# Graph network on one core: the first relation layer sums by key in transposed form, VectorE adds the carried total, the root term is stored transposed

## The chip, the cores and the metric

One core of one Trainium2 chip runs the whole program. The metric is device time in microseconds: 2306.49 us is the median of three runs of the kernel before (2306.41 to 2308.03).

## What is computed

Four graph layers follow one another over 50,000 nodes with 128 features, each with a residual and a layer norm: attention with 8 heads, two GCN convolutions, a 4-head GAT, and two relational convolutions (ten relations). Edges are grouped by destination key; sums over the edges of a destination are sums over runs of equal keys. The part that the change touches is the GAT's last stage and the first relational convolution:

```python
def _rgcn_layer(x, src, dst, edge_type, w_rel, root, bias):
    ...
    mean = (sums / jnp.maximum(cnt, 1.0)[:, None]).reshape(N, NUM_REL, -1)
    return jnp.einsum('nrd,rdo->no', mean, w_rel) + x @ root + bias
...
h = jax.nn.relu(_rgcn_layer(x, src, dst, edge_type, w_rel1, root1, b1))
return _rgcn_layer(h, src, dst, edge_type, w_rel2, root2, b2)
```

## The kernel before

The edges fill 98 tiles of 128 edges (T = 98). A *pass* is four tiles (UNROLL), the last one two. Every stage is a software pipeline written out by hand: in step k each engine works on tile k - lag, and within a step each engine's program order is the order of the code. Nothing reorders it, and engines meet only at semaphores.

`gat_rows` (1472 to 1667 us of the trace) finishes the GAT for the edge tiles, with slots of the dense node layers (`LastLayers`) dealt out between its steps. Per tile, TensorE sums by key (L1765 with the matrix `same` of equal keys, L1768 with `link`, which carries the total of the tile before), ScalarE reads the sum out (L1789), VectorE divides, adds and normalises (L1835 to L1844, L1227). Then the root term of the next layer is made tile by tile: transposition (L1774, lag 18), ScalarE copy (L1803, lag 19), product with `root1` (L1779, lag 20), and a VectorE addition of the bias (L1847, lag 21). SP stores it to `x_root` (L1859) at the end of a pass. ScalarE's `exponential` (L1222) for a pass waits for VectorE's last `rows_of` (L1227) of the pass before, and VectorE's next `rows_of` waits for it.

`relation_rows(hidden=True)` (1670 to 1985 us) is the first relational convolution. Per tile: GpSimd gathers 128 source rows (L829); TensorE transposes them (L1968) and multiplies them by ten relation matrices in three groups of two, four and four (L1960); ScalarE begins the weighted sum (L2006) and VectorE goes on with eight multiply-adds (L2048); GpSimd adds the two halves (L1925). Then TensorE sums by key (L1976, L1978), ScalarE reads out (L2019), VectorE adds the root term loaded from `x_root` (L2067), ScalarE applies Relu (L1999), TensorE transposes (L1989), ScalarE copies (L2024), TensorE multiplies by `root2c` (L1985) and VectorE adds to Y (L2057). GpSimd also adds a bias row (L1929). Hidden rows go to the table H through SP. `TileLoads` brings `same` (256 KB) and one row of marks of `link` (2 KB) per pass. GpSimd clears the three `link` buffers first, and SP waits for that.

`relation_rows(hidden=False)` (1985 to 2303 us) is the second convolution, from the same code. It also scatters its output rows by GpSimd (L1934).

Of the kernel before, what the change touches and what calls it, by code (L numbers as in the profile page):

```python
# [15 lines left out]
F = 128  # L16
# [157 lines left out]
def weight_memory(mem, W):  # L174

    for name, shape in (("ident", [F, F]), ("eps", [F, 1]), ("eps_squared", [F, 1]), ("Wsc", [F, F]), ("W1", [F, 2 * F]), ("W2c", [F, 2, F]),
                        ("root1", [F, F]), ("root2c", [F, F]), ("b_W1", [F, 2]), ("b_root1", [F, 1]),
                        ("bsc", [F, F]), ("b2c", [F, F]), ("b4c", [F, F]), ("one", [F, 1]), ("b_root1_rows", [F, F]),
                        ("Wq", [F, F]), ("Wkv", [F, 2, F]), ("bqk", [F, 2, F]), ("bv", [F, F]), ("Wgat_src", [F, F + GAT_HEADS]), ("w_dst", [F, GAT_HEADS])):
        W[name] = mem.sb(name, shape)  # L180
# [319 lines left out]
def prepare(nc, io, W, D, beside):  # L500
# [8 lines left out]
    with Phase(nc) as m:  # L509
# [27 lines left out]
            (W["b_root1_rows"][:, :], row_vector(io["L3_gnn_b1"])),  # L537
# [548 lines left out]
class TileLoads:  # L1086
# [4 lines left out]
    def __init__(self, nc, m, io, s, used, backwards=False):  # L1091
        self.io, self.s, self.used, self.backwards = io, s, used, backwards
# [12 lines left out]
    def load(self, sp, j):  # L1105
        n, tiles, count = j % LOADS, self.first(j), tiles_in(j)
        if j < LOADS:
            sp.wait_ge(self.s["link_cleared"], n + 1)
        wait(sp, self.s[self.used], UNROLL * (j - LOADS + 1))
        sp.dma_start(self.same_[n][:, 0:count, :], self.io["same"][:, tiles:tiles + count, :]).then_inc(self.s[f"tables_loaded{n}"], 16)  # L1110
        sp.dma_start(self.link_[n][self.slot:self.slot + 1, 0:count, :].rearrange("p t e -> p (t e)"),
                     self.marks[tiles:tiles + count, :].rearrange("(a t) e -> a (t e)", a=1)).then_inc(self.s[f"tables_loaded{n}"], 16)
# [608 lines left out]
def gat_rows(nc, io, W, D, beside):  # L1721
# [5 lines left out]
    with Phase(nc) as m:  # L1727
# [3 lines left out]
        x3T = [m.sb(f"x3T{u}", [F, F]) for u in range(2)]  # L1731
# [8 lines left out]
        with nc.Block() as block:  # L1740
# [15 lines left out]
            @block.tensor  # L1756
            def _(pe):
                def step(k):
                    if (t := at(k, 1)) is not None:
                        j, u, p = t // UNROLL, t % UNROLL, p_sum[t % 2]  # L1760
                        pe.wait_ge(s["weighted"], t + 1)
                        pe.wait_ge(s["joined"], j + 1)
                        loads.ready(pe, t)
                        wait(pe, s["whole_full"], t - 1)
                        last = nc.tensor.matmul(p[:, 0:width], loads.same(t), message[j % 2][:, u, :], start=True, stop=t == 0)  # L1765
                        if t > 0:
                            pe.wait_ge(s["whole_full"], t)
                            last = nc.tensor.matmul(p[:, 0:width], loads.link(t), whole[(t - 1) // UNROLL % 2][:, (t - 1) % UNROLL, :], start=False, stop=True)  # L1768
                        last.then_inc(s["summed"], 1)
                    if (t := at(k, 18)) is not None:  # L1770
                        v = t % 2
                        pe.wait_ge(s["normal_full"], t + 1)
                        wait(pe, s["x3T_full"], t - 1)
                        nc.tensor.transpose(p_T[v][:, 0:F], plane(D["Y"], t, 0, F), W["ident"][:, :]).then_inc(s["x3_transposed"], 1)  # L1774
                    if (t := at(k, 20)) is not None:
                        v = t % 2
                        pe.wait_ge(s["x3T_full"], t + 1)
                        wait(pe, s["root_full"], t - 1)
                        nc.tensor.matmul(p_root[v][:, 0:F], x3T[v][:, :], W["root1"][:, :], start=True, stop=True).then_inc(s["root_multiplied"], 1)  # L1779
                over_all_tiles(step, places, lambda i: beside.dense.pe(pe, i))  # L1780

            @block.scalar
            def _(act):
                def step(k):
# [14 lines left out]
                    if (t := at(k, 19)) is not None:  # L1799
                        v = t % 2  # L1800
                        act.wait_ge(s["x3_transposed"], t + 1)
                        wait(act, s["root_multiplied"], t - 1)
                        act.copy(x3T[v][:, :], p_T[v][:, 0:F]).then_inc(s["x3T_full"], 1)  # L1803
# [7 lines left out]
            def _(dve):  # L1811
                def step(k):
# [32 lines left out]
                    if (t := at(k, 21)) is not None:  # L1845
                        dve.wait_ge(s["root_multiplied"], t + 1)
                        nc.vector.tensor_tensor(plane(D["R"], t, 0, F), p_root[t % 2][:, 0:F], W["b_root1_rows"][:, :], ALU.add).then_inc(s["root_full"], 1)  # L1847
# [3 lines left out]
            def _(sp):  # L1851
                def step(k):
                    loads.step(sp, k)
                    if (t := at(k, 18)) is not None:
                        store_pass(sp, io["X3"], D["Y"], s["normal_full"], s["stored"], t)
                    if (t := at(k, 22)) is not None and ends_pass(t):
                        a = t // UNROLL * UNROLL
                        sp.wait_ge(s["root_full"], t + 1)
                        sp.dma_start(io["x_root"][:, a:t + 1, :], D["R"][:, a:t + 1, :]).then_inc(s["root_stored"], 16)  # L1859
# [6 lines left out]
def relation_rows(nc, io, W, D, table, w, hidden):  # L1866
# [7 lines left out]
    with Phase(nc) as m:  # L1874
# [13 lines left out]
        loads = TileLoads(nc, m, io, s, "summed")  # L1888
        if hidden:
            root = [m.sb(f"root{u}", [F, F]) for u in range(UNROLL)]  # L1890
            p_hT, p_out = m.pb("p_hT", [F, 512]), m.pb("p_out", [F, 512])
# [4 lines left out]
        with nc.Block() as block:  # L1896
# [18 lines left out]
            def _(pool):  # L1915
                m.clear_ended(pool)
                loads.clear(pool)
                for k in range(-3, STEPS):
# [7 lines left out]
                    if hidden:  # L1926
                        if (t := at(k, 1)) is not None:
                            y_ = plane(D["Y"], t, 0, F)
                            pool.tensor_tensor(y_, y_, W["b4c"][:, :], ALU.add).then_inc(s["y_biased"], 1)  # L1929
# [11 lines left out]
            def _(pe):  # L1941
# [21 lines left out]
                for k in range(STEPS):  # L1963
# [5 lines left out]
                    multiply(k, 1)  # L1969
                    if (t := at(k, 3)) is not None:  # L1970
# [3 lines left out]

                        wait(pe, s["whole_full"], t)
                        last = nc.tensor.matmul(p_sum[:, 0:F], loads.same(t), joined[v][:, :], start=True, stop=t == 0)  # L1976
                        if t > 0:
                            last = nc.tensor.matmul(p_sum[:, 0:F], loads.link(t), whole[1 - v][:, :], start=False, stop=True)  # L1978
                        last.then_inc(s["summed"], 1)
                    multiply(k, 2)  # L1980
# [5 lines left out]
                    if hidden and (t := at(k, 6)) is not None:  # L1986
                        pe.wait_ge(s["h_full"], t + 1)
                        wait(pe, s["hT_full"], t)
                        nc.tensor.transpose(p_hT[:, 0:F], plane(D["R"], t, 0, F), W["ident"][:, :]).then_inc(s["h_transposed"], 1)  # L1989

            @block.scalar
            def _(act):
                if not hidden:
                    act.preload_act_table_set("sqrt_and_others")
                for k in range(STEPS):
                    if hidden and (t := at(k, 5)) is not None:
                        v = t % 2
                        act.wait_ge(s["pre_full"], t + 1)
                        act.activation(plane(D["R"], t, 0, F), pre[v][:, :], ACT.Relu).then_inc(s["h_full"], 1)  # L1999
# [15 lines left out]
                    if (t := at(k, 3)) is not None:  # L2015
                        v = t % 2
                        act.wait_ge(s["summed"], t + 1)
                        wait(act, s["pre_full" if hidden else "y_full"], t - 1)
                        act.copy(whole[v][:, :], p_sum[:, 0:F]).then_inc(s["whole_full"], 1)  # L2019
                    if hidden and (t := at(k, 6)) is not None:  # L2020
                        v = t % 2
                        act.wait_ge(s["h_transposed"], t + 1)
                        wait(act, s["out_multiplied"], t - 1)
                        act.copy(hT[v][:, :], p_hT[:, 0:F]).then_inc(s["hT_full"], 1)  # L2024
# [8 lines left out]
            def _(dve):  # L2033
# [18 lines left out]
                for k in range(STEPS):  # L2052
                    if hidden and (t := at(k, 8)) is not None:
# [3 lines left out]
                        nc.vector.tensor_tensor(y_, p_out[:, 0:F], y_, ALU.add).then_inc(s["y_full"], 1)  # L2057
                    add_relations(k, 0, 4)
                    if not hidden and (j := last_of(k, 8)) is not None:
                        norm.invert(dve, j, UNROLL * (j - 1))  # L2060
                    if (t := at(k, 4)) is not None:
                        u, v = t % UNROLL, t % 2
                        dve.wait_ge(s["whole_full"], t + 1)
                        if hidden:
                            dve.wait_ge(s[f"root_loaded{u}"], 16 * (t // UNROLL + 1))
                            wait(dve, s["h_full"], t - 1)
                            nc.vector.tensor_tensor(pre[v][:, :], whole[v][:, :], root[u][:, :], ALU.add).then_inc(s["pre_full"], 1)  # L2067
                        else:
                            y = plane(D["Y"], t, 0, F)
                            nc.vector.tensor_tensor(y, whole[v][:, :], y, ALU.add).then_inc(s["y_full"], 1)  # L2070
# [91 lines left out]
```

## Time and profile before

| | before |
|---|---|
| median of three runs | 2306.49 us |
| the profiled execution | 2305.1 us |
| its span, first to last instruction | 2303.2 us |
| TensorE, VectorE, ScalarE, GpSimd busy | 88%, 80%, 61%, 60% |

Busy shares are means over stages with different limits; a stage is read by itself. A busy time counts an instruction from its start to its end, and the next one on an engine usually begins before that end. What an instruction occupies of an engine is therefore the time from its start to the next start, called its slot below.

### The profile page before, as it was taken

The numbers are of one execution on the slowest core, as the hardware profiler recorded it, in microseconds if no ns is written. First come the engines' busy times: TensorE is split into PE (matmuls) and PEld (weight loads), VectorE is DVE, ScalarE is ACT, GpSimd is POOL, SyncE is SP. The second block draws the span as 40 slices with busy tenths as digits, with TensorE's granted clock in tenths as the row PEclk, the third lists the DMA queues.
The fourth block names the chain that finished last, engine by engine and source line by source line (L and its number), as shares of the span: only waits on it lengthen the run. The fifth ranks groups of instructions, "written<-read, shape, count | busy, mean of one in ns | idle before, by whom it ended". The sixth has DMA issues, their size and how long they took to land. (4 is left out here: it accounts for less than half of the span.)

```text
span 2303.2 us, 49559 instructions
## 1 busy us (share of the span) xinstructions
PE 2019.1 (88%) x12267; PEld 1564.9 (68%) x12267; DVE 1851.9 (80%) x5917; ACT 1400.7 (61%) x4588; POOL 1383.5 (60%) x1681
## 2 busy tenths in 40 slices
PE   4999999999778849997788997677789999799995
PEld 4887788888656649996666996466556666455553
DVE  4777899999769958885775776699868888698885
ACT  2778777777656537775666885455434444355553
POOL 2554888887256755545885762333165656478886
PEclk9999999999889969998998998899889999899997
DMA  7676787777445445655885564455433333212221
GB/s 136 225 243 214 262 263 260 265 262 254 151 169 159 154 142 179 187 169 185 245 248 172 184 192 140 129 161 181 147 99 86 85 90 87 62 54 64 66 66 37
DMA packets 289322, 372.92 MB, mean 162 GB/s; under 512 B 58598, under 2 KB 142321, under 8 KB 289044
## 3 DMA queue, kind: packets, MB, share of 16 engines
q1 hardware_dynamic: 251426, 319.08, 43.4%
q0 software_dynamic: 25088, 50.17, 7.6%
q10 hardware_dynamic: 12530, 0.50, 0.4%
q8 instruction: 109, 1.79, 0.3%
q14 instruction: 169, 1.38, 0.2%
HBM read 165.12 MB, written 205.75 MB: 161 GB/s over the span
## 5 line engine op out<-in xcount | busy, mean ns | idle before, releaser
L2048 DVE SCALAR_TENSOR_TENSOR phase_added<-phase_p_w,relation,phase_added 128x128 f32<-128x128 f32 x1176 | 338.0, 344 | 10.8 <-PE phase_p_w L1960 7.9
L1960 PE MATMUL phase_p_w<-w_rel,phase_rowsT 128*128 128x512 f32 (+1 forms) x588 | 254.6, 526 | 0.4 <-ACT phase_rowsT L2014 0.4
L1960 PE MATMUL phase_p_w<-w_rel2c,phase_rowsT 128*128 128x512 f32 (+1 forms) x588 | 239.6, 526 | 0.4 <-ACT phase_rowsT L2014 0.4
L262 ACT ACTIVATE phase_sq<-phase_y 128x512 f32<-128x512 f32 x294 | 181.7, 633 | 92.4 <-DVE phase_y L395 88.9
L497 POOL TENSOR_TENSOR phase_o<-phase_y,phase_r 128x512 f32<-128x512 f32 x98 | 103.3, 1054 | 215.7 <-ACT phase_r L459 109.9
L829 POOL DMA_INDIRECT phase_rows<-X,src_row x196 | 187.2, 955 | 62.4 <-PE phase_p_T L1644 39.7
L829 POOL DMA_INDIRECT phase_rows<-H,src_row x196 | 190.2, 970 | 55.0 <-issue 41.4
L325 PEld LDWEIGHTS phase_p_h<-W2c,phase_g 128*128 128x128 f32 x1568 | 197.2, 203 | 35.2 <-issue 35.2
L325 PE MATMUL phase_p_h<-W2c,phase_g 128*128 128x128 f32 x1568 | 204.5, 287 | 13.9 <-DVE phase_y L386 13.9
L332 PE MATMUL phase_p_g<-phase_x1T,W 128*128 128x512 f32 x392 | 205.7, 607 | 3.5 <-ACT phase_x1T L272 2.2
L408 POOL TENSOR_TENSOR phase_x<-phase_y,phase_r 128x512 f32<-128x512 f32 x98 | 104.6, 1067 | 173.1 <-DVE phase_r L288 172.2
L283 DVE TENSOR_REDUCE phase_ss<-phase_sq 128x4 f32<-128x512 f32 x294 | 198.7, 676 | 10.5 <-ACT phase_sq L262 9.2
L2048 DVE SCALAR_TENSOR_TENSOR phase_added<-phase_p_w,relation,phase_begun 128x128 f32<-128x128 f32 x392 | 119.5, 347 | 85.2 <-PE phase_p_w L1960 84.3
L1925 POOL TENSOR_TENSOR phase_joined<-phase_added 128x128 f32<-128x128 f32 x196 | 90.7, 463 | 130.5 <-DVE phase_added L2048 128.9
L2006 ACT ACTIVATE phase_begun<-phase_p_w,relation 128x128 f32<-128x128 f32 x392 | 122.4, 363 | 72.3 <-PE phase_p_w L1960 71.1
L277 ACT ACTIVATE phase_g<-phase_p_g,b_W 128x512 f32<-128x512 f32 x196 | 133.1, 679 | 48.4 <-PE phase_p_g L332 48.3
L1976 PEld LDWEIGHTS phase_p_sum<-phase_joined,phase_same 128*128 128x128 f32 x392 | 68.1, 189 | 118.0 <-POOL phase_joined L1925 62.6
L256 PEld LDWEIGHTS phase_p_y<-Wsc,phase_xT 128*128 128x128 f32 x784 | 106.4, 198 | 60.5 <-issue 58.6
L448 PE MATMUL phase_p_hT<-phase_x3T,root 128*128 128x512 f32 x196 | 113.9, 665 | 31.2 <-DVE phase_y L491 31.0
L350 ACT ACTIVATE phase_x<-phase_y,phase_r 128x128 f32<-128x128 f32 x392 | 136.3, 401 | 6.6 <-PEq L848 6.6
L1960 PEld LDWEIGHTS phase_p_w<-w_rel2c,phase_rowsT 128*128 128x128 f32 x588 | 97.8, 193 | 56.2 <-issue 48.4
L2019 ACT COPY phase_whole<-phase_p_sum 128x128 f32<-128x128 f32 x196 | 52.0, 265 | 137.4 <-PE phase_p_sum L1978 136.5
(273 smaller groups left out, 6314.8 us busy)
## 6 DMA issues: line engine op xcount, KB each, us to landing
H<-phase_h SPq DMA_DIRECT2D x196, 256.0 KB, 3.2
X<-phase_x SPq DMA_DIRECT2D x196, 256.0 KB, 4.1
phase_same<-same_keys SPq DMA_DIRECT2D x168, 256.0 KB
phase_xT<-in_x_columns SPq DMA_DIRECT2D x98, 256.0 KB
Z<-phase_x SPq DMA_DIRECT2D x98, 256.0 KB, 2.4
phase_x<-X SPq DMA_DIRECT2D x98, 256.0 KB
out<-phase_o SPq DMA_DIRECT2D x98, 256.0 KB
H<-R SPq DMA_DIRECT2D x48, 256.0 KB, 2.5
```

The lines of the kernel that those rows point to most:

```text
L256: last = self.nc.tensor.matmul(self.P[bank][:, t, :], self.buf(lhsT, g)[:, t, :], self.W[weight][:, :], start=True, stop=True)
L262: act.activation(self.buf(dst, g)[:, :, :], self.buf(src, g)[:, :, :], ACT.Square).then_inc(self.S[dst], 1)
L277: act.activation(self.buf(dst, g)[:, :, :], self.P[bank][:, :, :], ACT.Relu, bias=bias).then_inc(self.S[dst], 1)
L283: self.nc.vector.tensor_reduce(self.buf(dst, g)[:, :], self.buf(src, g)[:, :, :], AX.X, ALU.add).then_inc(self.S[dst], 1)
L325: last = self.nc.tensor.matmul(self.P["p_h2"][:, t, :], self.buf(f"g{k}", g)[:, t, :], self.W["W2c"][:, k, :], start=(k == 0), stop=(k == 1))
L332: self.nc.tensor.matmul(self.P[f"p_g{k}"][:, :, :], self.W["W1"][:, k * F:(k + 1) * F], self.buf("x1T", g)[:, :, :], start=True, stop=True ...
L350: act.activation(self.buf("x2", g)[:, t, :], self.buf("y2", g)[:, t, :], ACT.Copy, scale=self.buf("r2", g)[:, t:t + 1]).then_inc(self.S["x ...
L448: self.nc.tensor.matmul(self.P["p_hT"][:, :, :], self.W["root1"][:, :], self.buf("x3T", g)[:, :, :], start=True, stop=True).then_inc(self. ...
L829: pool.indirect_dma_start(out=out[t % GATHERS][:, :], out_offset=None, in_=table, in_offset=bass.IndirectOffsetOnAxis(ap=index, axis=0)).t ...
L1960: nc.tensor.matmul(p_w[(PARTS * (t % UNROLL) + n) % BANKS][:, 0:b - a, :], rowsT[v][:, :], w[:, a:b, :], start=True, stop=True).then_inc(s ...
L2006: act.activation(begun[v][:, r, :], p_w[PARTS * (t % UNROLL) % BANKS][:, r, :], ACT.Copy, scale=plane(D["relation"], t, PAIR + r, PAIR + r ...
L2048: nc.vector.scalar_tensor_tensor(out=added[v][r % 2][:, :], in0=p_w[(PARTS * (t % UNROLL) + n) % BANKS][:, r % RG, :], scalar=plane(D["rel ...
```

## The change

In `gat_rows` the transpositions of a pass go into one bank of four tiles. One ScalarE copy, one product (with `root1` as the stationary operand, so that the root term comes out transposed) and one ScalarE Identity with a bias per partition follow per pass; VectorE's 98 bias additions are gone. In the first relation layer the sum by key is made transposed, with `joined` as the stationary operand. The carried total is no longer a TensorE product: the marks are loaded spread over all partitions (256 KB per pass), and VectorE makes `marks x last column of the total before + sum` as its second instruction of a step. That takes the place of ScalarE's read-out; GpSimd adds the root term, and Relu writes the transposed hidden rows directly. They are transposed back only for the table H. TensorE's sum stands after the last product group of its step, not between the second and the third. The second relation layer keeps its code.

```diff
-    (W["b_root1_rows"][:, :], row_vector(io["L3_gnn_b1"])),
...
 class TileLoads: def load(self, sp, j):
-        if j < LOADS:
+        if j < LOADS and not self.spread:
             sp.wait_ge(self.s["link_cleared"], n + 1)
...
+        if self.spread:
+            marks = self.marks[tiles:tiles + count, :].rearrange("t e -> (t e)")
+            sp.dma_start(self.link_[n][:, 0:count, :].rearrange("p t e -> p (t e)"), row_vector(marks))...
+        else:  # as before, one row
...
 gat_rows, tensor:
+   if (t := at(k, 18)) is not None:
+       wait(pe, s["x3T_full"], j - 1)
+       nc.tensor.transpose(p_T[j % 2][:, u * F:(u + 1) * F], plane(D["Y"], t, 0, F), W["ident"][:, :])
+   if (t := at(k, 20)) is not None and ends_pass(t):
+       nc.tensor.matmul(p_root[j % 2][:, 0:(b - a) * F], W["root1"][:, :], x3T[j % 2][:, 0:b - a, :], ...)
 gat_rows, scalar:
+   if (t := at(k, 21)) is not None and ends_pass(t):
+       act.activation(D["R"][:, a:b, :]..., p_root[j % 2][:, 0:(b - a) * F], ACT.Identity, bias=W["b_root1"][:, :])
+   if (t := at(k, 19)) is not None and ends_pass(t):
+       act.copy(x3T[j % 2][:, 0:b - a, :]..., p_T[j % 2][:, 0:(b - a) * F])
 gat_rows, vector:
-   if (t := at(k, 21)) is not None:
-       nc.vector.tensor_tensor(plane(D["R"], t, 0, F), p_root[t % 2][:, 0:F], W["b_root1_rows"][:, :], ALU.add)
...
 relation_rows:
+   loads = TileLoads(nc, m, io, s, "whole_full" if hidden else "summed", spread=hidden)
 relation_rows, gpsimd:
-   loads.clear(pool)
+   if not hidden:
+       loads.clear(pool)
+   if (t := at(k, 5)) is not None:       # hidden only, between the joined and the bias additions
+       pool.wait_ge(s["whole_full"], t + 1)
+       pool.wait_ge(s[f"root_loaded{u}"], 16 * (t // UNROLL + 1))
+       wait(pool, s["hT_full"], t - 1)
+       pool.tensor_tensor(pre[v][:, :], whole[v][:, :], root[u][:, :], ALU.add)
 relation_rows, tensor (hidden):
     multiply(k, 1)
+    multiply(k, 2)
     if (t := at(k, 3)) is not None:
+        wait(pe, s["whole_full"], t)
+        nc.tensor.matmul(p_sum[:, 0:F], joined[v][:, :], loads.same(t), start=True, stop=True)
-        last = nc.tensor.matmul(p_sum[:, 0:F], loads.link(t), whole[1 - v][:, :], start=False, stop=True)
-    multiply(k, 2)
     if (t := at(k, 7)) is not None:
         nc.tensor.matmul(p_out[:, 0:F], hT[v][:, :], W["root2c"][:, :], start=True, stop=True)
+        nc.tensor.transpose(p_h[:, 0:F], hT[v][:, :], W["ident"][:, :])
 relation_rows, scalar (hidden):
+   at(k, 6): act.activation(hT[v][:, :], pre[v][:, :], ACT.Relu)
-   at(k, 3): act.copy(whole[v][:, :], p_sum[:, 0:F])
-   at(k, 6): act.copy(hT[v][:, :], p_hT[:, 0:F])
+   at(k, 8): act.copy(plane(D["R"], t, 0, F), p_h[:, 0:F])
 relation_rows, vector (hidden), after the addition to Y and ahead of add_relations(k, 0, 4):
+   if (t := at(k, 4)) is not None:
+       dve.wait_ge(s["summed"], t + 1); loads.ready(dve, t); wait(dve, s["whole_full"], t); wait(dve, s["pre_full"], t - 1)
+       nc.vector.scalar_tensor_tensor(out=whole[v][:, :], in0=loads.link(t), scalar=whole[1 - v][:, F - 1:F], in1=p_sum[:, 0:F],
+                                      op0=ALU.mult, op1=ALU.add)
-       nc.vector.tensor_tensor(pre[v][:, :], whole[v][:, :], root[u][:, :], ALU.add)
```

## Rows read from the trace of the kernel before

**Rows 1.** The page, busy time of the whole span: us, share, instructions.
```profile
PE 2019.1 (88%) x12267; PEld 1564.9 (68%) x12267; DVE 1851.9 (80%) x5917; ACT 1400.7 (61%) x4588; POOL 1383.5 (60%) x1681
```
**Rows 2.** Busy time by stretch, columns: length, PE, PEld, DVE, ACT, POOL, granted clock, DMA.
```profile
1500.00:1600.00 100.00, 77.08 (x532) 63.55 (x532) 95.75 (x328) 56.95 (x213) 33.47 (x63) 1.00 0.55 172
1680.00:1970.00 290.00, 290.00 (x1319) 187.87 (x1318) 250.37 (x951) 139.93 (x567) 170.64 (x283) 1.00 0.29 82
2100.00:2200.00 100.00, 99.88 (x375) 53.18 (x374) 87.74 (x323) 51.66 (x187) 83.06 (x103) 1.00 0.23 66
```
**Rows 3.** Timeline, TensorE, one tile of the first relation layer: start, length.
```profile
1799.15 0.27 PE L1968 MATMUL phase_p_T<-ident,phase_rows 128*128 128x128 f32 x1
...
1800.12 0.39 PE L1976 MATMUL phase_p_sum<-phase_joined,phase_same 128*128 128x128 f32 x2
1800.34 0.39 PE L1978 MATMUL phase_p_sum<-phase_whole,phase_link 128*128 128x128 f32 x2
1800.57 1.02 PE L1960 MATMUL phase_p_w<-w_rel,phase_rowsT 128*128 128x512 f32 x2
...
1802.19 0.27 PE L1968 MATMUL phase_p_T<-ident,phase_rows 128*128 128x128 f32 x1
```
**Rows 4.** Timeline, VectorE, the same tile; in brackets idle time before and its releaser.
```profile
1799.63 0.28 DVE L2057 TENSOR_TENSOR Y<-phase_p_out,Y 128x128 f32<-128x128 f32 x1
1800.33 0.61 DVE L2048 SCALAR_TENSOR_TENSOR phase_added<-phase_p_w,relation,phase_begun 128x128 f32<-128x128 f32 x2 [0.41 <-PE phase_p_w L1960]
...
1801.37 0.28 DVE L2067 TENSOR_TENSOR phase_pre<-phase_whole,phase_root 128x128 f32<-128x128 f32 x1
1801.63 1.13 DVE L2048 SCALAR_TENSOR_TENSOR phase_added<-phase_p_w,relation,phase_added 128x128 f32<-128x128 f32 x4
```
**Rows 5.** Timeline, GpSimd, the same tile.
```profile
1799.80 0.45 POOL L1925 TENSOR_TENSOR phase_joined<-phase_added 128x128 f32<-128x128 f32 x1 [1.06 <-DVE phase_added L2048]
1800.21 0.45 POOL L1929 TENSOR_TENSOR Y<-Y,b4c 128x128 f32<-128x128 f32 x1
1800.81 0.96 POOL L829 DMA_INDIRECT phase_rows<-X,src_row  x1
```
**Rows 6.** Timeline, GpSimd, two tiles of the second relation layer.
```profile
2182.26 0.96 POOL L829 DMA_INDIRECT phase_rows<-H,src_row  x1 [0.30 <-ACT Y L2030]
...
2185.21 0.97 POOL L829 DMA_INDIRECT phase_rows<-H,src_row  x1 [0.30 <-issue]
```
**Rows 7.** VectorE groups, 1500 to 1600 us: count, busy, mean ns, idle before.
```profile
L1227 DVE TENSOR_SCALAR Y<-Y,phase_norm_moments_kept,phase_norm_inverse 128x128 f32<-128x128 f32 x55 | 20.1, 366 | 2.6 <-ACT phase_norm_inverse L1222 2.6
L1847 DVE TENSOR_TENSOR R<-phase_p_root,b_root_rows 128x128 f32<-128x128 f32 x54 | 14.7, 273 | 0.0
```
**Rows 8.** Timeline, VectorE, GAT stage.
```profile
1542.28 0.27 DVE L1847 TENSOR_TENSOR R<-phase_p_root,b_root_rows 128x128 f32<-128x128 f32 x1
1542.47 0.34 DVE L1227 TENSOR_SCALAR Y<-Y,phase_norm_moments_kept,phase_norm_inverse 128x128 f32<-128x128 f32 x1
...
1543.91 1.53 DVE L1823 SCALAR_TENSOR_TENSOR Y<-phase_grown,Y 128x512 f32<-128x512 f32 x1
```
**Rows 9.** ScalarE groups, 1500 to 1600 us.
```profile
L1803 ACT COPY phase_x3T<-phase_p_T 128x128 f32<-128x128 f32 x55 | 14.4, 263 | 9.9 <-PE phase_p_root L1779 8.5
...
L277 ACT ACTIVATE phase_hT<-phase_p_hT,b_root 128x512 f32<-128x512 f32 x8 | 5.4, 672 | 0.0
```
**Rows 10.** Timeline, start of the first relation layer.
```profile
1669.64 0.38 SPq L1901 DMA_DIRECT2D w_rel<-in_L_gnn_w_rel  x1
...
1670.18 1.45 POOL L1099 MEMSET phase_link<- 128x512 f32 x3 [3.69 <-POOLq L1740]
...
1677.42 0.45 PE L1968 MATMUL phase_p_T<-ident,phase_rows 128*128 128x128 f32 x1 [12.60 <-DMA phase_rows<-X,src_row]
```
**Rows 11.** The loads of L856, a row vector spread over 128 partitions, 256 KB each.
```profile
DMA to landing us min/median/max: 4.3/4.8/5.2
```

More of the change, by code:

```diff
@@ L1730, in gat_rows @@
         mean = m.sb("mean_h", [F, UNROLL, F])
-        x3T = [m.sb(f"x3T{u}", [F, F]) for u in range(2)]
+        x3T = four("x3T", F)
         inverse = m.sb("inverse", [F, UNROLL, H4])
@@ L1973, in _ @@
                         loads.ready(pe, t)
[L1975 to L1980 removed]
+                        if hidden:
+                            wait(pe, s["whole_full"], t)
+                            nc.tensor.matmul(p_sum[:, 0:F], joined[v][:, :], loads.same(t), start=True, stop=True).then_inc(s["summed"], 1)
+                        else:
+                            wait(pe, s["whole_full"], t)
+                            last = nc.tensor.matmul(p_sum[:, 0:F], loads.same(t), joined[v][:, :], start=True, stop=t == 0)
+                            if t > 0:
+                                last = nc.tensor.matmul(p_sum[:, 0:F], loads.link(t), whole[1 - v][:, :], start=False, stop=True)
+                            last.then_inc(s["summed"], 1)
+                    if not hidden:
+                        multiply(k, 2)
                     if hidden and (t := at(k, 7)) is not None:
@@ L2057, in _ @@
                         nc.vector.tensor_tensor(y_, p_out[:, 0:F], y_, ALU.add).then_inc(s["y_full"], 1)
+                    if hidden and (t := at(k, 4)) is not None:
+                        v = t % 2
+                        dve.wait_ge(s["summed"], t + 1)
+                        loads.ready(dve, t)
+                        wait(dve, s["whole_full"], t)
+                        wait(dve, s["pre_full"], t - 1)
+                        p = p_sum[:, 0:F]
+                        if t == 0:
+                            nc.vector.tensor_copy(whole[v][:, :], p).then_inc(s["whole_full"], 1)
+                        else:
+                            nc.vector.scalar_tensor_tensor(out=whole[v][:, :], in0=loads.link(t), scalar=whole[1 - v][:, F - 1:F], in1=p,
+                                                           op0=ALU.mult, op1=ALU.add).then_inc(s["whole_full"], 1)
                     add_relations(k, 0, 4)
@@ L2060, in _ @@
                         norm.invert(dve, j, UNROLL * (j - 1))
-                    if (t := at(k, 4)) is not None:
-                        u, v = t % UNROLL, t % 2
+                    if not hidden and (t := at(k, 4)) is not None:
+                        v = t % 2
                         dve.wait_ge(s["whole_full"], t + 1)
[L2064 to L2070, printed above, removed]
+                        y = plane(D["Y"], t, 0, F)
+                        nc.vector.tensor_tensor(y, whole[v][:, :], y, ALU.add).then_inc(s["y_full"], 1)
                     if not hidden and (j := last_of(k, 6)) is not None:
```

68 lines of the change are left out of this document (34 added, 34 removed).

## The prediction

> **What bounds the kernel now.** The page's busy times come first: TensorE 88%, VectorE 80% [rows 1]. These are means, so the table by stretch comes next. In it the two touched stages have different limits. In the GAT's last stage VectorE is busy 95.75 of 100 us, with TensorE at 77 [rows 2]; in the first relation layer TensorE is busy 290 of 290 us and VectorE 250 [rows 2]. The second relation layer is not edited.
>
> The timeline of one tile shows what the relation layer's step consists of. The same transposition starts at 1799.15 and at 1802.19, so a step takes 3.04 us, and TensorE's instructions stand end to end [rows 3]. VectorE in the same step waits 0.41 us for TensorE's product [rows 4]; what it must do takes 3.04 - 0.41 = 2.63 us. GpSimd waits 1.06 us for VectorE [rows 5], so its work takes 3.04 - 1.06 = 1.98 us. In the GAT stage the group list shows 55 tiles in 100 us [rows 7], that is 1.82 us per tile and 7.3 us per pass of four. VectorE is idle there for little else than ScalarE's inverse deviation, 2.6 us in 100 [rows 7].
>
> **The change part by part.**
>
> *Relation layer, TensorE.* The product with `link` goes. Its slot is from 1800.34 to the next start at 1800.57, 0.23 us [rows 3]. The sum with `same` stays with its operands exchanged, 128 columns either way, slot 0.22 us [rows 3]; moving it behind the third product group changes no length. Transposition and product of the hidden rows keep their sizes. So TensorE's step falls to 3.04 - 0.23 = 2.81 us, and over 97 tiles (the first has no carried total) that is 97 x 0.23 = 22.3 us if TensorE stays the bound. It does if the others fit into 2.81 us:
>
> - VectorE loses L2067, slot 1801.37 to 1801.63 = 0.26 us [rows 4], and gains a multiply-add with one operand in PSUM and one in SBUF. The nearest row is L2048, four in 1.13 us, 0.28 each with the pipeline's tail [rows 4]. Its bounds are 0.26 and the 0.35 that single rows of that group last at most (an estimate from 0.61 for two [rows 4], less one slot of 0.26). I take 0.28: 2.65 us of 2.81, and 2.72 at worst. The new instruction waits for the sum of TensorE's step before, done while VectorE still works on its eight multiply-adds, so it ends no wait late. Queued behind it are those eight; they wait for the second product group anyway (the 0.41 us [rows 4]), and that slack shrinks to about 0.16.
> - GpSimd gains an addition of 128x128 from SBUF, like L1925 and L1929, which start 0.41 us apart and last 0.45 [rows 5]. Its work becomes 1.98 + 0.45 = 2.43 us. The upper bound takes the 1.28 us that a gather occupies when GpSimd runs without a pause (0.30 idle + 0.97 [rows 6]): three additions of 0.45 and 1.28 make 2.63. Both fit. Behind the new addition stand the bias addition and the gather for a tile four steps ahead; nobody waits for them within the step.
> - ScalarE loses a read-out and keeps the rest: 140 of 290 us busy before [rows 2], fewer after.
> - The marks come as 256 KB per pass in place of 2 KB. The nearest row is L856, the same spreading of a row vector, 4.8 us to landing [rows 11]. A pass takes 4 x 2.81 = 11.2 us and loads are issued a pass and more ahead, so it is hidden; without that cover it would cost up to 4.8 us per pass.
>
> TensorE waits for `whole` of the tile before ahead of each sum. VectorE makes it in the same step some 0.7 us earlier than the sum's new place at the step's end (an estimate from the slots: VectorE's eight end about 0.95 us into TensorE's next step, then L2057 and the new instruction, 1.5 in all; the sum starts at 2.26). This wait costs nothing, and 0.1 to 0.3 us a tile if VectorE ran that much later. I take 22 us, bounds 13 (a step of 2.90) and 24.
>
> *GAT stage.* VectorE loses 98 bias additions. They last 273 ns [rows 7] but overlap with the next; the slot is 1542.28 to 1542.47, 0.19 us [rows 8]. So 98 x 0.19 = 18.6 us, and 98 x 0.273 = 26.8 as upper bound. TensorE's columns stay the same, in fewer instructions. ScalarE loses four copies of 263 ns [rows 9] per pass and gains a copy of four tiles and an Identity with bias of four tiles. The nearest row for the latter is L277, 672 ns [rows 9]; the copy has no bias, so 0.6 to 0.67. The net is +0.2 us per pass of 7.3, on an engine busy 57 of 100 us [rows 2]: off the path by its load.
>
> Its place is not free, however. In program order the new Identity, the Exp of `grown` and the logarithm of the norm fall into the same step of a pass, and in the next step VectorE's `rows_of` waits for the exponential that follows them. Today that wait costs 2.6 us in 100 [rows 7]. VectorE will reach it about two slots (0.38 us) sooner, ScalarE about 0.3 us later (0.67 less two copies that go). Dense slots fall between them irregularly; I charge 0.2 us per pass, 24.5 x 0.2 = 5 us, bounds 0 and 0.67 (16 us). This gives 18.6 - 5 = 13.5 us, bounds 2 and 22 (a part of the 26.8, since the last tiles drain with VectorE waiting).
>
> *Starts and the rest.* GpSimd no longer clears three buffers, 1.45 us ahead of the first gather, for which TensorE waits until 1677.42 [rows 10]. Against it, the first spread loads join the same crowded stretch; at worst one landing of 4.8 us [rows 11] stands ahead of that gather. I take a gain of 0.5 us, bounds +1.5 and -3. The drain has the same number of lags: Relu now feeds the product directly, and the last rows of H leave one transposition and one copy later; 0, bounds 1 us either way. One weight load fewer at the program's start is worth at most its issue, 0.38 us [rows 10]; 0.
>
> *Sum.* 22 + 13.5 + 0.5 = 36 us. The profiled execution took 2305.1 us (span 2303.2), so 2269.1; the median of the runs lies 1.4 us above it: 2270.5 us.
>
> **The rivals.**
>
> *GpSimd becomes the bound of the relation layer.* In the second layer its gathers start 2.95 us apart (2182.26, 2185.21) with one addition and two indirect transfers [rows 6]. If one addition more brought the first layer there too, its step would be 2.95, the gain 97 x 0.09 = 9 us, and the time 2283. Against it: the first layer has one indirect transfer, and 1.06 us of idle time [rows 5].
>
> *The GAT stage keeps its time.* If ScalarE's inverse deviation is late by its full 0.67 us in every pass, 2 of 13.5 us are left: 2306.5 - 22 - 2 - 0.5 = 2282. For it: the wait exists today [rows 7]. Against it: ScalarE also sheds its waits for the root products, 8.5 us in 100 [rows 9], since these are now a pass behind.
>
> *Slower: VectorE is held by the new GpSimd addition.* In the GAT stage a VectorE instruction that reads two SBUF tensors took 1.53 us beside a long GpSimd addition [rows 8]. If VectorE's multiply-adds were held so by h us per tile, the step would be 2.63 + h. With the GAT's 14 us gained, it decides at a step of 3.04 + 14/98 = 3.18, h = 0.55. Two of the three additions held, h = 0.90, make 3.53: 98 x 0.49 - 14 = +34, 2340 us. Against it: L2048 starts at 1800.33 inside L1929 (1800.21 to 1800.66) and two still last 0.61 us together [rows 4, 5]; these read PSUM, and so does the new one. The Trainium skill, SBUF — State Buffer, section SBUF: two separate sides, says that only a VectorE instruction with two SBUF inputs or in a two-port mode contends with a GpSimd instruction for a port. By that rule the new instruction is not held, the removed L2067 was the one exposed, and the sum stays at 2270.5 in place of 2340; the trace agrees so far.
>
> *No effect:* the step stays at 3.04 because something unseen sets it, and the GAT stage stays too.
>
> **How the numbers follow.** Forecast 0.61; GpSimd's bound 0.12 (2283); GAT stage unchanged 0.16 (2282); both of these 0.03 (2295); no effect 0.03; slower 0.05 (2340). The forecast's own range, from the bounds of its terms, is 2260 to 2280. Reaching to the rivals at 2282 and 2283, and below to the upper ends of both terms, the range is 2256 to 2287. Faster by over 0.2% (4.6 us, about what a measurement of this kernel can tell from no change): 0.92; same 0.03; slower 0.05.
>
> **What would show it.** After the change the relation layer's transposition should recur every 2.81 us with TensorE still end to end, VectorE's wait for the product at 0.1 to 0.2 us, and GpSimd still idle for VectorE. In the GAT stage a pass should take 6.7 to 6.8 us in place of 7.3, with VectorE busy above 90% and its wait for L1222 longer than now. The prediction is wrong if TensorE waits for `whole` or `joined` in each step, if multiply-adds last longer beside GpSimd, or if VectorE's share of the GAT stage falls below 90% at the same pass time.

## The result and the profile after

The changed kernel takes 2283.59 us, the median of 4 runs (2282.56 to 2285.72), against 2307.26 (2306.41 to 2313.55) for the kernel before on the same chip: a ratio of 0.989, 95% interval 0.9876 to 0.9903, or 23.7 us less. A second set of 4 runs gave 2284.72 us and 0.9898 (0.9883 to 0.9913). The forecast was 2270.5 us with a range of 2256 to 2287: the sign and the range held, and the gain was two thirds of the 36 us worked out. The profiled execution took 2285.72 us, with a span of 2283.9.

To find the missing third the span is cut at instructions that every version has: the GAT stage's first clearing of `link` (its start), SP's load of `w_rel` (start of the first relation layer), and the second layer's clearing (its end).

| us | before the GAT stage | GAT stage | first relation layer | second layer |
|---|---|---|---|---|
| before | 1470.6 | 199.1 | 316.0 | 317.6 |
| after | 1475.3 | 193.3 | 296.4 | 318.9 |
| after, second profile | 1472.4 | 192.8 | 297.3 | 319.2 |

The first and the last column hold no edit of weight; from profile to profile the first spreads over 8.8 us, and the profile of before has the shortest, so the 19.3 us between the two spans is an understatement. The edited stages gained 5.8 + 19.6 = 25.4 us, near the 23.7 of the medians. Of 13.5 us forecast for the GAT stage only some 6 came; of the relation layer's 22.5 with its start some 19.

The table by stretch (columns as in [rows 2]):

```profile
1500.00:1600.00 100.00, 80.62 (x477) 61.84 (x477) 90.94 (x289) 61.74 (x192) 39.90 (x70) 0.97 0.55 172
1680.00:1945.00 265.00, 265.00 (x1119) 164.66 (x1118) 246.38 (x943) 117.33 (x465) 208.04 (x373) 1.00 0.39 111
```

In the relation layer TensorE is still busy all the time, now beside a VectorE at 246 of 265 us. In the GAT stage VectorE fell from 95.75 to 90.94 of 100 us [rows 2]: work went away, and part of what it freed became idle time. The forecast's sign of failure for that stage, a share below 90% at the same pass time, was not quite met: the share is just above, and 58 tiles were done in 100 us (1510 to 1610) where before did 56.

One tile of the relation layer, TensorE, as [rows 3]:

```profile
1800.20 0.27 PE L1981 MATMUL phase_p_T<-ident,phase_rows 128*128 128x128 f32 x1
1800.31 1.88 PE L1973 MATMUL phase_p_w<-w_rel,phase_rowsT 128*128 128x512 f32 x4
1802.03 0.38 PE L1991 MATMUL phase_p_sum<-phase_same,phase_joined 128*128 128x128 f32 x2
1802.25 0.39 PE L2004 MATMUL phase_p_out<-root2c,phase_hT 128*128 128x128 f32 x2
1802.47 0.27 PE L2006 MATMUL phase_p_h<-ident,phase_hT 128*128 128x128 f32 x1
1802.58 0.60 PE L1973 MATMUL phase_p_w<-w_rel,phase_rowsT 128*128 128x256 f32 x2
1803.01 0.27 PE L1981 MATMUL phase_p_T<-ident,phase_rows 128*128 128x128 f32 x1
```

The transposition recurs after 2.81 us, end to end: the forecast's figure. VectorE and GpSimd in the same step, as [rows 4, 5]:

```profile
1800.63 0.28 DVE L2073 TENSOR_TENSOR Y<-phase_p_out,Y 128x128 f32<-128x128 f32 x1
1800.83 0.34 DVE L2084 SCALAR_TENSOR_TENSOR phase_whole<-phase_link,phase_whole,phase_p_sum 128x128 f32<-128x128 f32 x1
1801.37 0.61 DVE L2064 SCALAR_TENSOR_TENSOR phase_added<-phase_p_w,relation,phase_begun 128x128 f32<-128x128 f32 x2 [0.20 <-PE phase_p_w L1973]
1801.90 1.64 DVE L2064 SCALAR_TENSOR_TENSOR phase_added<-phase_p_w,relation,phase_added 128x128 f32<-128x128 f32 x6
```

```profile
1800.80 0.45 POOL L1932 TENSOR_TENSOR phase_joined<-phase_added 128x128 f32<-128x128 f32 x1 [0.43 <-DVE phase_added L2064]
1801.21 0.46 POOL L1939 TENSOR_TENSOR phase_pre<-phase_whole,phase_root 128x128 f32<-128x128 f32 x1
1801.62 0.45 POOL L1942 TENSOR_TENSOR Y<-Y,b4c 128x128 f32<-128x128 f32 x1
1802.22 0.96 POOL L828 DMA_INDIRECT phase_rows<-X,src_row  x1
```

VectorE keeps a wait of 0.20 us for TensorE's product, so its work is 2.61 us; GpSimd keeps 0.43 us, so it is not the bound.

The GAT stage's wait, VectorE's group of `rows_of` over 1510 to 1610 us (count, busy, mean ns, idle before it; [rows 7] has it for before over 1500 to 1600, and the 2.6 us are the same over 1510 to 1610), then ScalarE's chain and VectorE in one pass of the changed kernel:

```profile
L1230 DVE TENSOR_SCALAR Y<-Y,phase_norm_moments_kept,phase_norm_inverse 128x128 f32<-128x128 f32 x58 | 21.6, 373 | 7.7 <-ACT phase_norm_inverse L1225 7.5
```

```profile
1558.93 0.69 ACT L1806 ACTIVATE R<-phase_p_root,b_root 128x512 f32<-128x512 f32 x1
1559.52 0.29 ACT L1216 ACTIVATE phase_norm_dev<-phase_norm_moments_kept,eps 128x4 f32<-128x4 f32 x1
1559.71 0.19 ACT L459 ACTIVATE phase_r<-phase_sd 128x4 f32<-128x4 f32 x1
1559.80 0.57 ACT L272 COPY phase_x3T<-phase_p_x3T 128x512 f32<-128x512 f32 x1
1560.27 0.28 ACT L1793 COPY phase_whole<-phase_p_sum 128x132 f32<-128x132 f32 x1
1560.43 0.22 ACT L1225 ACTIVATE phase_norm_inverse<-phase_norm_dev 128x4 f32<-128x4 f32 x1
```

```profile
1558.37 0.27 DVE L1185 BATCH_NORM_STATS2 phase_norm_stats<-Y 128x6 f32<-128x128 f32 x1
1560.69 0.42 DVE L1230 TENSOR_SCALAR Y<-Y,phase_norm_moments_kept,phase_norm_inverse 128x128 f32<-128x128 f32 x1 [2.05 <-ACT phase_norm_inverse L1225]
```

The wait is 7.5 us in 100 instead of 2.6. Here VectorE stood 2.05 us for a 0.22 us exponential (L1225) that ScalarE reached only behind the new Identity (L1806, 0.59 us to the next start), the norm's logarithm (L1216), an exponential and a copy of the dense part (L459, L272), and the read-out of a sum (L1793). How much of the 2.05 us is the Identity's is worked out under identity_late.

### The profile page after: what moved, and what is told of

Read it like the earlier page. It is cut to its first block and busy times, and to the rows that moved or that the text cites. A ratio compares the mean times of both kernels' runs of the same rounds, so it can differ in the third digit from the quotient of the medians.

```text
span 2283.9 us, 48578 instructions
## 1 busy us (share of the span) xinstructions
PE 1994.5 (87%) x11927; PEld 1529.1 (67%) x11927; DVE 1839.4 (81%) x5819; ACT 1384.8 (61%) x4442; POOL 1426.5 (62%) x1776
## 5 line engine op out<-in xcount | busy, mean ns | idle before, releaser
L2064 DVE SCALAR_TENSOR_TENSOR phase_added<-phase_p_w,relation,phase_added 128x128 f32<-128x128 f32 x1176 | 329.3, 343 | 10.8 <-PE phase_p_w L1973 7.8
L1973 PE MATMUL phase_p_w<-w_rel,phase_rowsT 128*128 128x512 f32 (+1 forms) x588 | 238.9, 525 | 0.4 <-ACT phase_rowsT L2032 0.4
L2064 DVE SCALAR_TENSOR_TENSOR phase_added<-phase_p_w,relation,phase_begun 128x128 f32<-128x128 f32 x392 | 119.6, 347 | 68.8 <-PE phase_p_w L1973 67.3
L828 POOL DMA_INDIRECT phase_rows<-Z,src_row x98 | 93.6, 955 | 69.7 <-PE phase_p_sum L1160 64.8
L1973 PEld LDWEIGHTS phase_p_w<-w_rel,phase_rowsT 128*128 128x128 f32 x588 | 97.4, 192 | 56.5 <-issue 25.4
L1932 POOL TENSOR_TENSOR phase_joined<-phase_added 128x128 f32<-128x128 f32 x196 | 90.5, 462 | 71.3 <-DVE phase_added L2064 69.1
```

The source lines that it names most:

```text
L828: pool.indirect_dma_start(out=out[t % GATHERS][:, :], out_offset=None, in_=table, in_offset=bass.IndirectOffsetOnAxis(ap=index, axis=0)).t ...
L1973: nc.tensor.matmul(p_w[(PARTS * (t % UNROLL) + n) % BANKS][:, 0:b - a, :], rowsT[v][:, :], w[:, a:b, :], start=True, stop=True).then_inc(s ...
L2064: nc.vector.scalar_tensor_tensor(out=added[v][r % 2][:, :], in0=p_w[(PARTS * (t % UNROLL) + n) % BANKS][:, r % RG, :], scalar=plane(D["rel ...
```

## The experiments

Three sets, each timed against the kernel before on its chip.

**gat_alone and relation_alone.** Half of the change each.

```diff
gat_alone:       after's gat_rows, before's relation_rows and TileLoads
relation_alone:  before's gat_rows, after's relation_rows and TileLoads
```

> Only the GAT stage's part of the change; the relation layers are those of before (so the stored root term is transposed for a layer that reads it untransposed: the values of that layer are not the reference's, its work is the same). Theory: the pass falls from 7.28 to about 6.9 us, the stage gains 6 to 8 us, the time is 2298 to 2301, and VectorE's wait for the inverse deviation (L1225 of the changed kernel) is 6 to 8 us in 100. The forecast's own term would give 13.5 us, 2293. Rival (the GAT part gains nothing that lasts, the changed kernel's gain is all from the relation layer): 2305 to 2308.

> Only the relation layer's part; the GAT stage is that of before (the root term arrives untransposed for a layer that adds it transposed: other values, same work). Theory: step of 2.81 us, 21 us gained between the first transposition and the last tile's first product, 0.6 at the start, 2.4 lost in the drain: 19.6 in all, 2286 to 2288. The two parts alone then add up to the whole change within 2 us. Rival (the drain's loss is an accident of one execution): 22 us, 2284.

Measured: gat_alone 2304.02 us, ratio 0.9973 (0.9963 to 0.9983); relation_alone 2294.36, 0.9925 (0.9907 to 0.9943); before 2310.51. The gains, 6.5 and 16.2 us, add up to 22.7 of the whole's 23.7. gat_alone's gain is in the 6 to 8 us expected, though its time is above the range stated, as before took 2310.51 on this chip. relation_alone fell short of the 19.6 expected: in its profile the time before the GAT stage is 7.0 us longer than in before's. Their own stages: GAT 190.2 us in gat_alone and 199.2 in relation_alone; relation layer 316.0 and 296.9. So the relation layer gains 19.1 us alone as in the whole, and its half leaves the GAT stage at the 199.1 us of before. The GAT stage gains 8.9 us alone and 5.8 to 6.3 in the whole, with the same code in it; most of the shortfall is in this stage.

**identity_late and identity_small.** Place (one step later, behind the exponential) or length of the new Identity.

```diff
identity_late, gat_rows, scalar:
-   if (t := at(k, 21)) ...: act.activation(D["R"]..., p_root..., ACT.Identity, bias=...)   # ahead of norm.exponential
    if (t := at(k, 14)) is not None:
        norm.exponential(act, t)
+   if (t := at(k, 22)) ...: act.activation(D["R"]..., p_root..., ACT.Identity, bias=...)
identity_small:
-   act.activation(D["R"][:, a:b, :]..., p_root[j % 2][:, 0:(b - a) * F], ...)
+   act.activation(D["R"][:, a, 0:4], p_root[j % 2][:, 0:4], ...)
```

> The changed kernel with ScalarE's pass-wide Identity one step later, behind the exponential of the norm in program order instead of ahead of it. Theory (VectorE waits because the Identity's 0.67 us stands ahead of the exponential): VectorE's wait for the inverse deviation falls from 7.2 to 2 to 4 us in 100, the pass from 6.9 to about 6.65 us, the time by 3 to 6 us to 2278 to 2281. Rival (TensorE's chain of sums, with ScalarE's read-outs and the granted clock that fell to half after its idle stretches, sets the pass): the wait stays near 7 us in 100 and the time within 1.5 us of the changed kernel's 2283.6.

> The changed kernel with the Identity cut to four columns of 512 (most of the stored root term is left out; its wait, its place and its signals stay). Theory: as for the Identity put behind the exponential, since 0.45 us less stands ahead of the exponential: 2278 to 2281. Rival (TensorE's chain and clock set the pass): 2283 within 1.5 us. If the Identity is costly by its load and not by its place, this one gains and the one with the late Identity does not.

Measured: identity_late 2275.86 us, ratio 0.9847 (0.983 to 0.9863); identity_small 2279.2, 0.9863 (0.9846 to 0.9879). `rows_of` over the same 100 us, in identity_late and then in identity_small:

```profile
L1230 DVE TENSOR_SCALAR Y<-Y,phase_norm_moments_kept,phase_norm_inverse 128x128 f32<-128x128 f32 x63 | 25.0, 398 | 2.5 <-ACT phase_norm_inverse L1225 2.1
```

```profile
L1230 DVE TENSOR_SCALAR Y<-Y,phase_norm_moments_kept,phase_norm_inverse 128x128 f32<-128x128 f32 x61 | 22.6, 371 | 4.0 <-ACT phase_norm_inverse L1225 3.7
```

The wait falls from 7.5 to 2.1 us when the same Identity stands behind the exponential, and to 3.7 when it is cut to 4 columns (250 ns still) but stays in front. Its slot falls from 0.59 to 0.16 us by that cut, and some 70% of the wait goes with it: what costs is the time that stands ahead of the exponential, and the full length behind it costs little. Tiles in 100 us go from 58 to 63, the stage from 193.3 to 183.4 us (61 and 187.4 for the small one). identity_late gained more than the 3 to 6 us expected. The two rows of identity_late and after by stretch, 1510 to 1610 us:

```profile
1510.00:1610.00 100.00, 83.37 (x505) 62.60 (x504) 95.76 (x307) 67.09 (x209) 36.42 (x69) 1.00 0.59 191
```

```profile
1510.00:1610.00 100.00, 80.80 (x481) 62.23 (x479) 90.71 (x288) 64.54 (x199) 38.76 (x69) 0.97 0.56 178
```

VectorE is back at 95.76, and the granted clock at 1.00 from 0.97. The rival named TensorE's chain and its clock, and it has a part too. gat_alone runs the changed kernel's GAT code, with the clock at 1.00 in this stretch and a wait of 5.6 us. In the pass shown above, ScalarE takes 2.47 us from the read-out of the sum (L1793) to the start of L1225 in the changed kernel (1557.96 to 1560.43) and in gat_alone (1558.63 to 1561.10), and 1.77 in identity_late. VectorE waits 2.05 us, 1.05 and 0.34. For gat_alone:

```profile
1561.35 0.41 DVE L1226 TENSOR_SCALAR Y<-Y,phase_norm_moments_kept,phase_norm_inverse 128x128 f32<-128x128 f32 x1 [1.05 <-ACT phase_norm_inverse L1221]
```

So 0.7 of the 1.7 us between the first and the last is the Identity in front. The other 1.0 is a read-out that comes later: VectorE runs out of work 0.68 us after its start in the changed kernel, and 1.67 us after it in gat_alone. In the changed kernel TensorE had stood 2.00 us for VectorE, and then the granted clock was 0.50 from 1554.5 to 1557.0, the lower of its two levels; two products of a sum last 0.65 us there where they last 0.39 at 1.00:

```profile
1554.50 0.65 PE L1768 MATMUL phase_p_sum<-phase_message,phase_same 128*128 128x132 f32 x2
```

That the clock made the read-out late is read from these traces; no run set the clock. Over the whole stage the six profiles with this GAT code have 190.2 us (gat_alone) to 194.2 (root_on_vector) and waits of 11.2 to 16.2 us, and the two of identity_late and identity_again 183.4 and 184.1 us with 6.6 and 6.8. The Identity's place is thus worth 6 to 11 us, and some 4 us of the stage differ between profiles of the same code.

**late_and_early.** identity_late with ScalarE's copy for the table H one step earlier, to test the drain: the stretch from the last tile's first product to the next layer's first clearing, 2.4 us longer than before.

```diff
 relation_rows, scalar:
-   if hidden and (t := at(k, 8)) is not None:
+   if hidden and (t := at(k, 7)) is not None:
        act.copy(plane(D["R"], t, 0, F), p_h[:, 0:F])
```

> identity_late with one more edit: ScalarE copies the hidden rows back for the store one step earlier (lag 7 in place of 8). Theory (the drain of the first relation layer became 2.4 us longer because the last rows of H are stored one step later, so the next layer begins later): the stretch from the last tile's first product to the next layer's first clearing falls from 16.0 us towards 13.7 us, the relation layer from 297.0 to about 295, the time to about 2274 us, 1 to 2.5 us below identity_late. Rival 1 (the drain is longer for another reason, the order of VectorE's additions or the sum at the end): the stretch stays at 16.0 us and the time at 2276 us. Rival 2 (the copy one step earlier makes ScalarE wait for the transposition in the dense part): the step grows above 2.81 us and the time is above 2276 us.

Measured: 2274.57 us (2271.52 to 2276.39), ratio 0.9848 (0.9835 to 0.9862); the drain is unchanged, 2.6 us from VectorE's last instruction to the next layer's clearing where identity_late has 2.5. The theory fell: the late store of H is not what holds the layer's end. The rows of the block's last instructions on each queue told what does; before, then after, one line each for GpSimd and VectorE (duration ns min/median/max, first and last start):

```profile
L1896 POOLq DRAIN  x1: 8747/8747/8747, 1975.9 to 1975.9; - x1
L1896 DVEq DRAIN  x1: 24/24/24, 1985.1 to 1985.1; - x1
```

```profile
L1902 POOLq DRAIN  x1: 8559/8559/8559, 1956.0 to 1956.0; - x1
L1902 DVEq DRAIN  x1: 24/24/24, 1962.8 to 1962.8; - x1
```

At the end of the layer each engine runs a DRAIN, and the next layer starts when all are through. GpSimd's lasts 8.6 to 8.7 us. Before, it ended at 1975.9 + 8.7 = 1984.6, just ahead of VectorE's at 1985.1. After, it begins 7.0 us behind the last tile's first product instead of 4.0 (GpSimd now has root additions to do in the drain), and ends at 1964.6, 1.8 us after VectorE's. That this sets the layer's end is what root_tail tests.

**root_tail and identity_again.** identity_late with the last three root additions on VectorE, and identity_late itself beside it.

```diff
 relation_rows, gpsimd:
-   if (t := at(k, 5)) is not None:
+   if (t := at(k, 5)) is not None and t < T - 3:
 relation_rows, vector, behind the carried total:
+   if t >= T - 3: nc.vector.tensor_tensor(pre[v][:, :], whole[v][:, :], root[u][:, :], ALU.add)
```

> identity_late with the root additions of the last three tiles of the first relation layer on VectorE in place of GpSimd. Theory (the drain became longer because GpSimd now works 3 us longer in it, and its own DRAIN instruction of 8.6 us, which follows its last addition, ends 1.8 us after VectorE and holds up the layer's end): GpSimd's DRAIN begins some 3 us earlier, VectorE ends last again, and from VectorE's last instruction to the next layer's first clearing it takes 0.7 us in place of 2.5; the relation layer falls from 297.0 to 295 to 296 us and the time from 2276 to about 2274 us. Rival (the layer's end is held by something else, the late store of H or TensorE's queue): the 2.5 us stay and the time is 2276 us.

> identity_late unedited, to stand beside root_tail on the same chip. All theories: 2274 to 2277 us.

Measured: root_tail 2272.53 us (2272.23 to 2275.12), ratio 0.9843 (0.9829 to 0.9857); identity_again 2276.98, 0.9856 (0.984 to 0.9871). The intervals of the ratios overlap, and the edit explains only a part of the 4 us between the medians; the place is what it shows. In root_tail:

```profile
L1902 POOLq DRAIN  x1: 8871/8871/8871, 1942.0 to 1942.0; - x1
L1902 DVEq DRAIN  x1: 24/24/24, 1953.1 to 1953.1; - x1
```

GpSimd's DRAIN ends at 1950.9, ahead of VectorE, as expected, and from VectorE's last instruction (1951.32 + 1.49) to the next clearing (1953.54) it takes 0.73 us instead of 2.5. From the last tile's first product to that clearing it takes 15.3 us instead of 16.0: 0.7 of the 1.8 us came, since VectorE's last additions to `Y` now stand 1.24 us apart instead of 0.93 and it ends 1.05 us later in the drain. TensorE's products that they wait for ran at a granted clock of 0.50 (1945.5 to 1949.5), two of them in 0.77 us, where in identity_again it was 1.00 (1949.5 to 1953.0) and they took 0.46. The layer as a whole went from 297.0 to 295.5; the other 0.8 us lies ahead of the drain and is not explained.

**sum_between, carry_late and root_on_vector.** The three places that the change chose in the relation layer, each undone in the changed kernel.

```diff
sum_between, tensor:      multiply(k, 1), sum, multiply(k, 2)     # after: multiply(k, 1), multiply(k, 2), sum
carry_late, vector:       Y, add_relations(k, 0, 4), carried total, add_relations(k, 4, 8)     # after: Y, carried total, 0-4, 4-8
root_on_vector:           the root addition on VectorE behind the carried total, not on GpSimd
```

> The changed kernel with TensorE's sum back between the second and the third product group. Theory (the sum stands last because VectorE's carried total of the tile before comes only some 1.4 us into TensorE's step): the sum would start at 1.40 us of the step where the carried total is done at about 1.41, so TensorE waits some 0.1 us per tile at that place, the step is 2.9 us and the relation layer 302 to 311 us in place of 296.5. Rival (the order on TensorE does not matter, only the product that was taken away): step 2.81 us, layer 296 to 297 us, no wait of TensorE for the carried total.

> The changed kernel with VectorE's carried total behind the first four multiply-adds of its step, where the root addition stood before, instead of first. Theory (from the sum to the carried total and back to the next sum is a loop, and the four multiply-adds then stand in it: sum, TensorE's next transposition and first two product groups, four multiply-adds, carried total, sum): the step grows to 3.2 to 3.5 us, the relation layer to 335 to 365 us in place of 297, and TensorE waits for VectorE's carried total in each step. Rival (the carried total has slack wherever it stands in the step): 2.81 us and 297.

> The changed kernel with the root term added by VectorE in place of GpSimd, behind the carried total. Theory (VectorE's work of 2.65 us per step plus one addition of 0.26 makes 2.91, above TensorE's 2.81): the step is about 2.9 us, the relation layer 304 to 308 us in place of 296.5, with TensorE waiting for VectorE. Rival 1 (VectorE has room): 2.81 us and 296.5. Rival 2 (an addition of two SBUF tensors on VectorE is held beside GpSimd's additions): the step is 3.1 us or more, the layer above 320 us, and the added instruction lasts over 0.5 us.

Measured, one run each: sum_between 2308.55 us, step 3.08, layer 324.0; carry_late 2371.34, step 3.76, layer 387.1; root_on_vector 2290.18, step 2.81, layer 296.1 (its time above after's lies outside that layer).

In sum_between, TensorE and then VectorE:

```profile
1803.02 1.02 PE L1973 MATMUL phase_p_w<-w_rel,phase_rowsT 128*128 128x512 f32 x2
1804.07 0.46 PE L1989 MATMUL phase_p_sum<-phase_same,phase_joined 128*128 128x128 f32 x2
1804.36 1.02 PE L1973 MATMUL phase_p_w<-w_rel,phase_rowsT 128*128 128x512 f32 x2
1805.22 0.38 PE L2001 MATMUL phase_p_out<-root2c,phase_hT 128*128 128x128 f32 x2
```

```profile
1802.35 1.12 DVE L2061 SCALAR_TENSOR_TENSOR phase_added<-phase_p_w,relation,phase_added 128x128 f32<-128x128 f32 x4 [0.22 <-PE phase_p_w L1973]
1803.39 0.28 DVE L2070 TENSOR_TENSOR Y<-phase_p_out,Y 128x128 f32<-128x128 f32 x1
1803.59 0.34 DVE L2081 SCALAR_TENSOR_TENSOR phase_whole<-phase_link,phase_whole,phase_p_sum 128x128 f32<-128x128 f32 x1
```

The two products ahead of the sum fill 1.05 us where the two behind it take 0.86: a gap of 0.19 us, until 0.14 us after the carried total's end (1803.93). The slot of the sum itself is 0.29 us instead of 0.22, and the two make nearly all of the 0.27 us of the step. The direction was the theory's, but the size was 27 us over after's layer, not 5 to 15. A sum in that place closes a loop: sum, third product group, VectorE's last four multiply-adds, addition to `Y`, carried total, next sum. Each turn takes 3.08 us, more than the 3.04 of before. In carry_late the other four multiply-adds are in the loop, and TensorE's wait has a name:

```profile
1805.53 0.46 PE L1991 MATMUL phase_p_sum<-phase_same,phase_joined 128*128 128x128 f32 x2 [0.71 <-DVE phase_whole L2085]
```

Its 3.76 us was beyond the 3.2 to 3.5 expected. So both places carry the gain: with either undone, the 21 us of the product taken away are paid back, and with the second undone more than four times over.

In root_on_vector the theory fell, and the first rival held: VectorE had room. From 1700 to 1900 us its idle time ahead of the first multiply-adds fell from 14.3 us in 71 tiles to 0.1. The addition takes a slot of 0.20 us (L2088 at 1801.83, the next at 1802.03), and the idle time was 0.20 per tile: it fits with nothing left. The theory had taken 0.26 for it. The second rival, a VectorE addition held beside GpSimd's additions, was not put to the test in the steps read: there L2088 (1801.83 to 1802.11) stands beside GpSimd's gather (1801.44 to 1802.40), not beside an addition. GpSimd's share of the work costs nothing in the step and, by root_tail, a little in the drain.

## Why the prediction was right or wrong

*Relation layer's step: right.* TensorE loses 0.23 us per tile and stays the bound at 2.81 us. From the first transposition to the last tile's first product it took 294.5 us before and 273.2 after: 21.3 for the 22 forecast. VectorE's work is 2.61 us for 2.65 forecast, its wait 0.20 for 0.16. GpSimd's idle time is 0.43 for a forecast 2.81 - 2.43 = 0.38, so the rival of a GpSimd bound fell. So did that of a held VectorE: the new L2084 lasts 0.34 us beside L1932, and two multiply-adds (L2064 at 1801.37) still take 0.61 beside L1939 and L1942. By the rule of the Trainium skill (SBUF — State Buffer, section SBUF: two separate sides) only a VectorE instruction with two SBUF inputs or in a two-port mode contends with GpSimd, so one that reads PSUM for one operand is not held; the trace agrees.

*Wait for the carried total: right that it costs nothing, with the reason too loose.* The prediction gave it 0.7 us of slack and a price of 0.1 to 0.3 us a tile if VectorE ran later. carry_late and sum_between show prices of 0.95 and 0.27, because the wait sits in a loop through both engines.

*Start: right.* 7.78 to 7.20 us from the load of `w_rel` to the first transposition: 0.6 for the 0.5 taken.

*Drain of the relation layer: wrong.* "0, bounds 1 us either way"; from the last tile's first product to the next clearing it took 13.7 us before and 16.0 after, 2.4 lost. Lags were counted, but not which engine ends last: VectorE's end came 0.6 us later, and GpSimd's DRAIN 1.8 us after it. That second part was shown by root_tail.

*GAT stage: the mechanism right, the size wrong.* The step that failed is "I charge 0.2 us per pass, 24.5 x 0.2 = 5 us". Over the whole stage VectorE's wait for the inverse deviation is 6.0 us in before, 15.4 in the changed kernel's profile and 13.9 in its second: 9.4 and 7.9 more, or 0.38 and 0.32 us per pass. The bound of 0.67 us held; the value taken inside it did not. In gat_alone, with the same code, the wait grew by 5.2 us, just what was charged; so by the pass compared above part of the excess goes with the later read-outs of the changed kernel, which the prediction did not have, and not with the Identity alone. The second term that was too large is the 18.6 us for the removed additions. The stage's gain and the growth of the wait add up to 15.2 us in the changed kernel (5.8 + 9.4), 14.2 in its second profile, 14.1 in gat_alone and 16.3 in identity_late; why 2.3 to 4.5 us of the slots are missing is not shown.

So the sum was 36 where the stages gave 25: 7.7 too much in the GAT stage, 2.4 in the drain, 0.7 in the step. The forecast "VectorE above 90%" held at 90.9 and 90.7, but the pass came to 6.9 us and not 6.7 to 6.8. The time lies outside 2260 to 2280, the range that the terms' own bounds gave, although every term but the drain came inside its own bounds: the shortfalls came together. The stated range holds the result only because it was stretched to the rivals. The rivals at 2282 and 2283 came nearer to the time than the forecast, by luck: the GAT stage did not keep its time, and GpSimd did not become the bound.

The experiments led to a version faster than both kernels: identity_late, 34 to 35 us below before on two chips (0.9847 and 0.9856), and root_tail with it at 2272.53 us.

## What to carry to other kernels

When work is moved to an engine with idle time, ask what waits behind the place in its order, not whether its load allows it: here 0.67 us ahead of a 0.22 us exponential cost 6 to 11 us of a stage of 190, and with the same instruction behind it the wait was 6.6 us against 6.0 before the change. When a value goes from engine to engine and back, add up the loop, one turn of it against the step; a wait that was free with the sum behind the third product group cost 0.27 us a tile with it one position earlier. At the end of a stage look for the engine whose last queue instruction ends last, the DRAIN lines among them.

## What was not expected of the hardware

GpSimd's DRAIN at the end of a block lasts 7.6 to 9.6 us in the six blocks of the changed kernel's trace in which GpSimd issues indirect transfers (both relation layers among them), and 0.7 to 2.0 us in the six without any. In root_tail it begins 3.8 us behind the last tile's first product, 3.2 earlier than in identity_again (7.0), and lasts 8.87 us instead of 8.56: it was no wait for another engine's end. What it does in that time no run shows.
